# Smaller weight slabs, double-buffered q and k weights, and an earlier start of the first FFN product

### What does this kernel compute?

```python
def act_quant(x):
    scale = 127.0 / jnp.clip(jnp.max(jnp.abs(x), axis=-1, keepdims=True), 1e-05)
    return jnp.clip(jnp.round(x * scale), -128, 127) / scale
def weight_quant(w):
    scale = 1.0 / jnp.clip(jnp.mean(jnp.abs(w)), 1e-05)
    return jnp.clip(jnp.round(w * scale), -1, 1) / scale
# FFN: 1024 -> 4096 -> 1024
h = act_quant(x) @ weight_quant(w1).T
h = silu(depthwise_conv1d(h, conv_w, conv_b))      # 3 taps along the tokens
y = act_quant(h) @ weight_quant(w2).T
# attention, 16 heads of 64
q, k, v = split(x @ W_qkv.T)
out = softmax(q @ k.T / 8) @ v @ W_o.T + b_o
```

### What was edited?

Seven edits, all in layer 0:

- w1 is prepared in halves of a block (256 KB of f32) instead of whole blocks (512 KB), so in 64 steps a pass instead of 32. Its first two loads now wait for a `guard()`.
- `slg` holds two blocks instead of four, is allocated before the quantising stage, and its loads are 16 per product instead of 8.
- The first loads and the first matmuls of the first product wait for a guard taken at the start of the FFN, and for the quantised input chunk by chunk (`xsc_tag`), in place of a guard taken when they are emitted. At the other guards of the two products only the engines' counts are left.
- `amaxp` uses the buffer of `s_bc`.
- In attention, the q and k weights get two buffers and are loaded one head pair ahead; the exp output that shared their buffer has its own.
- The output projection's weights are loaded after the head pairs instead of before V.
- Only the column of ones in `V_tok` is set to 1, not all of it.

```diff
--- before.py
+++ after.py
...
@@ -327,7 +327,8 @@
             def load(key):
                 b = key % 2
                 ltags[key] = dma(cwl[b], H["slab"][b][:, :], src(key % NS),
-                                 wait=[cons.get(b)])
+                                 wait=[cons.get(b)] +
+                                      (guard() if key < 2 and lazy else []))
 
             def s_p1(k):
                 if k == 0:
...
@@ -421,7 +422,7 @@
         w2q, w2st, w2steps = prep_weight(w2h, wq2s, q2_col, "w2",
                                          True, False)
         w1q, w1st, w1steps = prep_weight(w1h, wq1s, q1_col, "w1",
-                                         False, True)
+                                         True, True)
 
         def prep_pre():
             cut = w2steps[:2 * HC + 1]
...
@@ -522,15 +523,19 @@
                 fsb = lambda n, s, d: fctx.enter_context(
                     nc.sbuf_tensor(uid(n), s, d))
                 xsc1 = fsb("xsc1", [128, DC * T], BF16)
+                slg = [fsb("slg", [128, 2 * DC * 128], BF16)
+                       for _ in range(2)]
+                callfence = guard()
+                xsc_tag = []
                 with ExitStack() as qctx:
                     qsb = lambda n, s, d: qctx.enter_context(
                         nc.sbuf_tensor(uid(n), s, d))
                     xln = qsb("xlnf", [128, DC * T], F32)
                     emit_ln(xln)
-                    amaxp = qsb("amaxp", [128, T], F32)
                     xi8 = qsb("xi8q", [128, T], I8)
                     s_bc = qsb("s1bc", [128, T], F32)
                     sv_bc = qsb("sv1bc", [128, T], F32)
+                    amaxp = s_bc
                     red("vector", amaxp[:, :],
                         bass.AP(xln, 0, [[DC * T, 128], [1, T], [T, DC]]),
                         ALU.max, absval=True, inc=Sdv)
...
@@ -558,19 +563,20 @@
                         wait=[w1st["q"]], inc=Sdv)
                     bcast_tok(s_tok, NT, s_bc[:, :])
                     b2 = bcast_tok(sv_tok, NT, sv_bc[:, :])
+                    q0_fence = Sdv.c
                     for dc in range(DC):
                         tt("vector", xi8[:, :], xln[:, dc * T:(dc + 1) * T],
                            s_bc[:, :], ALU.mult,
                            wait=[b2] if dc == 0 else (), inc=Sdv)
                         tt("vector", xsc1[:, dc * T:(dc + 1) * T], xi8[:, :],
                            sv_bc[:, :], ALU.mult, inc=Sdv)
+                        xsc_tag.append((Sdv, Sdv.c))
                     if DBG == "xsc1":
                         dma(CDN, dbg_t.ap()[:, 0:DC * T], xsc1[:, :],
                             wait=[(Sdv, Sdv.c)])
                         dma(CDN, dbg_t.ap()[:, DC * T:2 * DC * T],
...
                 atmp = fsb("atmp", [128, QT], F32)
                 t1tmp = fsb("t1tmp", [128, QT], F32)
                 yconv = fsb("yconv", [128, QT], F32)
@@ -589,33 +595,37 @@
                             uid("Hps"), [128, 1024], F32)) for _ in range(2)]
                         sc_done = [0, 0]
                         dv_done = [Sdv.c, Sdv.c]
-                        gtags = [None] * 8
+                        gtags = [None] * 16
                         def load1(g):
                             gtags[g] = dma(
...
                                 slg[g % 2][:, :],
-                                wq1s.ap()[g * 4:(g + 1) * 4, :, :]
+                                wq1s.ap()[g * 2:(g + 1) * 2, :, :]
                                     .rearrange("a p b -> p a b"),
                                 wait=[w1q[4 * g + 2], w1q[4 * g + 3],
                                       (Spe, Spe.c)] +
-                                     (guard() if g < 2 and q == 0 else []))
+                                     (callfence if g < 2 and q == 0 else []))
                         load1(0)
                         load1(1)
                         for hc in range(HC):
-                            g, b = hc // 4, hc % 2
+                            g, b = hc // 2, hc % 2
                             slab = slg[g % 2]
-                            soff = (hc % 4) * DC * 128
+                            soff = (hc % 2) * DC * 128
                             first_w = [gtags[g], (Ssc, sc_done[b]),
                                        (Sdv, dv_done[b])]
                             if hc < 2:
-                                first_w += guard()
+                                first_w += ([(Sdv, q0_fence)] + callfence
+                                            if q == 0 else [(Sdv, Sdv.c)])
                             for dc in range(DC):
+                                wmm = first_w if dc == 0 else ()
+                                if q == 0 and hc == 0:
+                                    wmm = list(wmm) + [xsc_tag[dc]]
                                 mm(H_ps[b][:, 0:512],
                                    slab[:, soff + dc * 128:
                                         soff + (dc + 1) * 128],
                                    xsc1[:, dc * T + qoff:dc * T + qoff + 512],
                                    start=(dc == 0), stop=(dc == DC - 1),
-                                   wait=first_w if dc == 0 else (),
+                                   wait=wmm,
                                    inc=Spe if dc == DC - 1 else None)
                             if q < NQ - 1:
                                 for dc in range(DC):
...
@@ -627,7 +637,7 @@
                                        start=(dc == 0), stop=(dc == DC - 1),
                                        inc=Spe if dc == DC - 1 else None)
                             pe_tag = Spe.c
-                            if hc % 4 == 3 and g + 2 < 8:
+                            if hc % 2 == 1 and g + 2 < 16:
                                 load1(g + 2)
                             if hc == HC - 1:
                                 slab_cons[0] = slab_cons[1] = pe_tag
...
@@ -703,23 +713,22 @@
                     with ExitStack() as octx:
                         O_ps = [octx.enter_context(nc.psum_tensor(
                             uid("Ops"), [128, 512], F32)) for _ in range(DC)]
-                        g2tags = [None] * 8
+                        g2tags = [None] * 16
                         def load2(g):
                             g2tags[g] = dma(
                                 CG[g % 2],
                                 slg[g % 2][:, :],
-                                wq2s.ap()[g * 4:(g + 1) * 4, :, :]
+                                wq2s.ap()[g * 2:(g + 1) * 2, :, :]
                                     .rearrange("a p b -> p a b"),
-                                wait=[w2q[8 * g + 6], w2q[8 * g + 7],
-                                      (Spe, Spe.c)] +
-                                     (guard() if g < 2 and q == 0 else []))
+                                wait=[w2q[4 * g + 2], w2q[4 * g + 3],
+                                      (Spe, Spe.c)])
                         load2(0)
                         load2(1)
                         o_pe = [0, 0]
                         for hc in range(HC):
-                            g, b = hc // 4, hc % 2
+                            g, b = hc // 2, hc % 2
                             slab = slg[g % 2]
-                            soff = (hc % 4) * DC * 128
+                            soff = (hc % 2) * DC * 128
                             tt("vector", xi2[:, :],
                                ysilu[:, hc * QT:(hc + 1) * QT], s2_bc[:, :],
                                ALU.mult,
@@ -732,7 +741,8 @@
                                 if dc == 0:
                                     wmm = [(Sdv, dv_tag), g2tags[g]]
                                     if hc == 0:
-                                        wmm += guard()
+                                        wmm += [(Sdv, Sdv.c),
+                                                (Ssc, Ssc.c)]
                                 mm(O_ps[dc][:, :],
                                    slab[:, soff + dc * 128:
                                         soff + (dc + 1) * 128],
...
@@ -765,18 +775,11 @@
                 emit_ln(xln)
                 V_tok = asb("avtok", [128, NT * NH * 65], BF16)
                 attn_o = asb("aout", [128, DC * T], BF16)
-                den = asb("aden", [128, T], BF16)
-                E_sb = asb("aE", [128, 1024], BF16)
-                Qp = asb("aQp", [128, T], BF16)
-                Kp = asb("aKp", [128, T], BF16)
-                wo_bf = asb("awo", [128, DC * D], BF16)
-                ch = wchain()
-                for ec in range(DC):
-                    wo_tag = dma(ch, wo_bf[:, ec * D:(ec + 1) * D],
-                                 woT.ap()[ec * 128:(ec + 1) * 128, :],
-                                 wait=(guard() if ec == 0 else ()))
                 if True:
-                    memset("vector", V_tok[:, :], 1.0, inc=Sdv)
+                    memset("vector",
+                           bass.AP(V_tok, 64,
```

(55 more changed lines are left out.)

### What did one profiled run look like?

How to read it: one execution, slowest core, us unless ns; L and a number is a source line. 1 busy time by engine, 2 the same in 40 slices (tenths; PEclk the granted TensorE clock), 3 DMA queues, 4 the chain that set the end, 5 groups by cost and what they waited for, 6 DMA issues and landing times.

```text
span 7396.0 us, 53214 instructions; the slowest of 8 cores (7365.0 to 7396.0 us)
## 1 busy us (share of the span) xinstructions
PE 3309.5 (45%) x13238; PEld 1229.2 (17%) x13238; DVE 2709.6 (37%) x4131; ACT 1657.2 (22%) x2352; POOL 360.8 (5%) x604
## 2 busy tenths in 40 slices
PE   1014555552455445555555424555443442434343
PEld 0001222210111111111111102222111111121011
DVE  3457555553121222121122365556551222143121
ACT  3201012110165445536545001211200000000000
POOL 1312000000000000000000000000000000000000
PEclk7555777776776666676677857877776886865687
DMA  5533221211000000000000011122111001000101
GB/s 154 176 86 101 79 66 52 83 60 29 9 5 5 9 9 4 6 9 5 5 9 5 13 34 58 59 77 66 46 60 23 12 12 23 12 4 14 23 12 57
DMA packets 139364, 290.55 MB, mean 39 GB/s; under 512 B 31522, under 2 KB 38722, under 8 KB 134466
## 3 DMA queue, kind: packets, MB, share of 16 engines
q0 software_dynamic: 125504, 240.36, 12.4%
q1 hardware_dynamic: 13572, 46.77, 2.0%
HBM read 229.01 MB, written 17.25 MB: 33 GB/s over the span
## 4 chain that ended last, share of the span: by engine, by line
PE 27%; DVE 26%; ACT 19%; DMA 16%; issue 9%; DVEq 1%; ACTq 1%; POOLq 0%; SPq 0%; POOL 0%
ACT aE L243 11%; PE Ops L199 7%; PE meps L199 3%; DVE yconv L219 3%; DVE t1tmp L219 3%; PE Hps L199 3%; DVE aden L237 3%; ACT aqk L243 3%; ACT atmp L243 2%; DMA w1sl<-w1h 2%; PE aqkps L199 2%; PE mops L199 2%; ACT ysilu L243 2%; DVE am2p L232 2%; DVE s2bc L232 2%
## 5 line engine op out<-in xcount | busy, mean ns | idle before, releaser
L199 PE MATMUL Hps<-xsc,slg 128*128 128x512 bf16 (+1 forms) x3584 | 694.3, 346 | 804.4 <-ACT ysilu L243 419.9
L243 ACT ACTIVATE aE<-aA 128x1024 bf16<-128x1024 f32 x512 | 524.3, 1024 | 504.2 <-PE aA L199 402.9
L199 PE MATMUL Ops<-xsc,slg 128*128 128x512 bf16 x2048 | 483.7, 387 | 155.4 <-DVE xsc L205 101.5
L199 PE MATMUL aA<-aKp,aQp 64*128 64x512 bf16 x1024 | 389.6, 579 | 273.2 <-ACT aE L243 253.9
L199 PEld LDWEIGHTS Hps<-xsc,slg 128*128 128x128 bf16 x3584 | 290.9, 110 | 1209.4 <-issue 1075.7
L243 ACT ACTIVATE atmp<-Hps,cbsb,cwsb 128x512 f32<-128x512 f32 x256 | 199.0, 777 | 1294.7 <-DVE hlsv L227 1252.7
L243 ACT ACTIVATE ln_scr<-x_sb 128x2048 bf16<-128x2048 f32 x48 | 91.7, 1910 | 1526.8 <-DVE x_sb L205 864.7
L199 PE MATMUL meps<-mxln,mew 128*128 128x512 bf16 x1024 | 253.3, 392 | 326.5 <-DVE mh L205 150.5
L199 PE MATMUL asps<-aQ,aK 65*128 65x512 bf16 x1024 | 335.4, 414 | 106.6 <-DMA aQ<-rowbuf 106.6
L219 DVE SCALAR_TENSOR_TENSOR t1tmp<-Hps,cwsb,atmp 128x511 f32<-128x511 f32 (+1 forms) x512 | 247.7, 484 | 347.8 <-ACT atmp L243 320.8
L243 ACT ACTIVATE aE<-asps 128x1024 bf16<-128x1024 f32 x256 | 262.2, 1024 | 195.6 <-PE asps L199 171.5
(11 more groups left out here) (186 smaller groups left out, 4037.6 us busy)
## 6 DMA issues: line engine op xcount, KB each, us to landing
slg<-wq1s POOLq DMA_DIRECT2D x64, 1024.0 KB, 5.2
slg<-wq2s POOLq DMA_DIRECT2D x64, 1024.0 KB, 5.2
w2sl<-w2h POOLq DMA_DIRECT2D x128, 256.0 KB, 3.5
w1sl<-w1h POOLq DMA_DIRECT2D x64, 512.0 KB, 4.5
x_sb<-x SPq DMA_DIRECT2D x8, 1024.0 KB, 5.0
out<-x_sb SPq DMA_DIRECT2D x8, 1024.0 KB, 3.9
ln_rbc<-rowbuf SPq DMA_DIRECT2D x6, 1024.0 KB
ln_mrbc<-rowbuf SPq DMA_DIRECT2D x6, 1024.0 KB
```

Source lines behind the costliest of these rows:

```text
L199: tp=tile_position: e.matmul(o, l, r, start=a, stop=b, tile_position=tp),
L243: s=scale, a=accum: e.activation(o, i, f, bias=b, scale=s, accum_out=a),
```

### How fast was the old version?

| what | before |
|---|---|
| time, median of 2 runs (lowest to highest) | 7398.65 us (7396.31 to 7400.99) |
| the profiled execution: time; span of its slowest core | 7397.58 us; 7396.0 us |
| busy: TensorE, VectorE, ScalarE, GpSimd | 3309.5, 2709.6, 1657.2, 360.8 us |
| first matmul of the first FFN product starts | 480.4 us |
| 100 to 215 us: TensorE, VectorE, ScalarE busy; DMA | 8.42, 72.06, 58.97 us; 234 GB/s |
| 215 to 390 us: TensorE, VectorE, ScalarE busy; DMA | 0.00, 85.58, 24.27 us; 163 GB/s |
| last VectorE reduction of the first token maxima | 211.60 us |
| TensorE waits of the first product (Hps) for slg | 120.3 us in 7 waits, the longest 65.4 us |
| TensorE waits of the second product (Ops) for slg | 44.1 us in 2 waits |
| TensorE waits of the q and k projection (aqkps) for aqk | 220.9 us in 8 waits |
| 232 matmuls of the second product, first quarter (eight a block) | 55.97 us |

### Did it help?

The kernel now needs 1.4% more time.

The changed kernel takes 7497.33 us (median of 7 runs, 7492.61 to 7505.21) against 7394.18 us of the kernel before in the same session (6 runs): ratio 1.0135, 95% interval 1.0122 to 1.0148, so 103 us slower, and within 2%.

The account below looks back on a forecast made before the run. TensorE idles until 480 us behind weight preparation and the first LayerNorm, so time added there is added to the end: 7399 + 205 - 77 - 70 + 20 = about 7475 us, with 7395 to 7545 holding it 8 times in 10.

Parts of the forecast that it names:

- loss of 205 us at the start: Start of the kernel: first matmul at about 685 us against 480, so +205 us.
- gains later: After the start: -77 us at head pair boundaries and -70 us at FFN phase starts.
- gain in the head pairs: Attention: q and k weights loaded a pair ahead save 11 us for each of seven head pairs, -77 us.
- the guard open at 212 us: Start of the kernel: the first w1 load waits until VectorE finishes the LayerNorm, at about 212 us.
- 2.6 us a step for pass 1: Weight preparation: pass 1 at 2.6 us a step over 64 steps, 166 us.
- 3.2 us for pass 2: Weight preparation: pass 2 at 3.2 us a step over 64 steps, 205 us.
- 52 us were taken for scales and quantising: After pass 2, before the first matmul: scales and quantising take 52 us.
- the means (50 us taken: Weight preparation: both means together take 50 us.
- 212 + 166 + 50 + 205 + 52 us: Time to first matmul: LayerNorm, pass 1, both means, pass 2, scales with quantising; about 685 us.
- -70 us at the starts: Starts of the FFN phases: waits for quantised weights, 164 us in the table, shrink by 70 us.
- +20 us for the second product: FFN second product: half-size groups last only about 3.9 us, near a load's landing, +20 us.

### Why was the prediction right, and where its terms were off?

**The direction and the size.** The prediction said about 7475 us, 76 us more than before, from a loss of 205 us at the start and gains later. The measured time is 7497.33 us (+103 us in the same session). The mechanism of the loss was right. The closeness of the sum owes something to luck: the loss at the start was 15 us smaller than forecast and the gain in the head pairs 39 us smaller, and the two misses offset each other in part. The main cause of the slowdown is the preparation of w1, which lost its overlap with the LayerNorm through the guard and got longer through the halves: with it put back as before and every other edit kept, the kernel takes 7308.2 us, ratio 0.9869 to the kernel before; with the w1 edits alone added to the kernel before, it takes 7624.43 us, ratio 1.0299.

**The lost overlap.** The prediction said that the guard on w1's first loads makes pass 1 wait until VectorE is through with the token maxima, and that w2's pass 1 is held with it by GpSimd's in-order queue. That is what happened: the first w1 load goes out at 201.8 us instead of about 105 us. Between two kernels with whole blocks and the change's edits elsewhere, one without the guard and one with it, the first matmul moved from 465.7 to 558.2 us, +92.5 us. Their first w1 load goes out at 104.6 and at 202.4 us, 98 us later; some 3 us of that come back between the passes, and 4 us behind pass 2, where the kernel with the guard also has slg loaded earlier. The prediction had the guard open at 212 us, where the LayerNorm ended in the kernel before; it opened 10 us sooner, because the LayerNorm no longer shares the DMA engines with the preparation: VectorE waited 12.5 us for the broadcast `ln_mrbc` instead of 23.7 us.

**The halves.** The prediction took 2.6 us a step for pass 1 and 3.2 us for pass 2. Measured: 158 us and 197 us over 64 steps, 2.5 and 3.1 us; the estimate was 15 us too long in all. With whole blocks and the same guard they took 106 and 158 us. The halves cost 118 us without the guard and 112 us with it. Of these 112 us, 92 us are the two passes: each has two buffers a weight, and each buffer's cycle holds a whole load, which went only from 4.5 to 3.1 us, while half as much is worked on. The chain of waits in pass 2, with halves:

```profile
504.05 2.94 DMA w1sl<-w1h
...
508.34 0.70 DVE w1g L205
...
510.15 2.95 DMA w1sl<-w1h
```

and with whole blocks and the same guard:

```profile
408.07 4.59 DMA w1sl<-w1h
...
416.89 4.40 DMA w1sl<-w1h
```

A cycle (from one load of a buffer to its next) went from 8.8 to 6.1 us for half the data: the load from 4.6 to 2.9 us, VectorE's three operations with their gaps from 3.1 to 2.1 us, and 1.1 us until GpSimd has issued the store and the next load, which did not shrink. (With whole blocks w2's loads go out in the same queue beside this pass, and one of its cycles takes 11.4 us.) The other 20 us lie between the passes: w1 and w2 now have equally many steps, so w2's mean is worked out just before w1's. The Trainium skill, "DMA: Bandwidth & Descriptors", section "Anatomy of one DMA — SWDGE (gpsimd) path", gives a fixed part of about 2.0 us for each such transfer besides bytes over 436 GB/s. The trace agrees on a fixed part: 3.1 us for 256 KB and 4.5 us for 512 KB leave about 1.7 us at no bytes; the part that grows is steeper here, 1.4 us for 256 KB against an estimate of 0.6 us by that page. With two w1 steps to one of w2 the first matmul came 17 us earlier: 9 us from a shorter pass 1, 7 us since w2's mean moved out from between w1's two passes (24 us shorter there, 17 us longer behind pass 2), and the rest from where the guard opened.

**The tail before the first matmul.** 52 us were taken for scales and quantising; 58 us were measured, against 71 us in the kernel before, where TensorE started 13.9 us after the last quantised chunk and now starts 1.5 us after it, since slg is already loaded. With the means (50 us taken, 55 us measured), the forecast of 212 + 166 + 50 + 205 + 52 us stands against 202 + 158 + 55 + 197 + 58 us. The first product's new chunk-by-chunk waits had no effect. Its first matmul still waits for a count of VectorE taken after the quantising (`dv_done`, set behind a memset), and the timeline shows it released by that memset:

```profile
670.55 6.51 PE L199 MATMUL Hps<-xsc,slg 128*128 128x512 bf16 x32 [56.60 <-DVE hlsv L253]
```

**The head pairs: the term that failed.** The prediction took 11 us for each of seven boundaries, -77 us; -37.6 us came. The boundary it was read from is the one between pairs 0 and 1, and there the loads stand behind a guard (pairs below 2). At a later boundary of the kernel before, the first load is issued 0.6 us after the normaliser's and runs beside it (chain of waits):

```profile
2494.55 1.62 DMA rowbuf<-aden
...
2497.33 5.59 DMA aqk<-wqkvT
...
2503.48 4.44 DMA aqk<-wqkvT
...
2508.16 1.01 PE aqkps L199 x2
```

From the last product to the next projection it was 33.3 us at the first boundary and 28.1 to 29.5 us at the other six; after, it is 22.3 to 23.2 us at all. That is 10.7 us once and 6.3 us on average six times, 48.3 us. What is left, the 13 us reciprocal, its way through DRAM and the product, is needed by the projection's own wait on VectorE. And 9.5 us were lost at pair 0: a guard before the first row-sum product now includes the prefetch for pair 1 and waits 11.9 us. With that prefetch issued after the row sums the wait disappeared.

**The FFNs.** -70 us at the starts and +20 us for the second product were expected, and -54 us in all came. That is near the -50 us expected only because both terms were too small: the second product cost 33 us, and everything else in the FFNs gave 87 us. The second product's eight stages take 528.5 us instead of 495.2 us, 4.2 us each. A slab of two blocks is used up in 3.6 us (16 matmuls in the chain of waits) and its load takes 3.7 us to land. In the first FFN TensorE now waits for slg 44 times, 19.1 us in all. No run changes the size of slg alone, so this cause is read from the trace and not tested. The small waits of the first quarter (times, then the longest):

```profile
PE Ops L199 <- DMA slg<-wq2s: 5.0, 10, 1.0
```

### What carries over to other kernels?

When a buffer is moved so that it lies on memory still in use, price the wait by what it used to overlap, here some 100 us of DMA and ScalarE work beside the LayerNorm, and follow every queue behind it. Before halving the load of a loop with two buffers, work out the buffer's whole cycle (load, work, issues of the next transfers): here half the data still took 6.1 of 8.8 us, and two passes got 92 us longer. Read a repeated boundary at more than its first occurrence, and look at which later guards will include a prefetch.

### What was not expected?

- The preparation's loads slowed the LayerNorm beside them: without them the first transpose of its token maxima started 12 us earlier (184.3 instead of 196.2 us). Two w1 loads of the kernel before took 11.0 and 10.8 us there, against about 4.5 us later.
- The store of one 4-byte value from each partition (512 bytes in all) to DRAM for a mean took 7 to 14 us to land in all kernels, more than a 1 MB load of slg in the kernel before (5.2 us); two such means in a row, with their other small transfers, took 55 us.
- A prefetch in the in-order queue of GpSimd holds a tiny transfer behind it: the first score product of pair 0 waited 8.3 us instead of 4.5 us once the prefetch stood ahead of its own load.
